# An mLSTM and channel-mix block: the state product behind the scores, then v, then the k transposes

**Profiler page.** How to read it: one execution, slowest core, us unless ns; L and a number is a source line. 1 busy time by engine, 2 the same in 40 slices (tenths; PEclk the granted TensorE clock), 3 DMA queues, 4 the chain that set the end, 5 groups by cost and what they waited for, 6 DMA issues and landing times.

```text
span 1680.3 us, 37020 instructions
## 1 busy us (share of the span) xinstructions
PE 1636.9 (97%) x12792; PEld 1458.7 (87%) x12792; DVE 1264.2 (75%) x2833; ACT 754.0 (45%) x1793; POOL 1030.5 (61%) x1506
## 2 busy tenths in 40 slices
PE   7899999999999999999999999999999999999996
PEld 5788888988889888888988889898888998888995
DVE  4587777787777787777787777788777778777774
ACT  3444345444445444444544444534444544434541
POOL 6175656675656666556666565666565667565665
PEclk9999999999999999999999999999999999999998
DMA  7101111101111101111101111101111110111110
GB/s 235 33 23 48 44 51 50 35 25 47 44 50 50 38 22 50 47 44 50 50 14 45 47 44 50 51 26 34 47 44 50 50 35 25 47 44 51 51 31 22
DMA packets 112396, 77.61 MB, mean 46 GB/s; under 512 B 7904, under 2 KB 108640, under 8 KB 112368
## 3 DMA queue, kind: packets, MB, share of 16 engines
q1 hardware_dynamic: 109904, 77.26, 16.0%
q10 hardware_dynamic: 2464, 0.01, 0.1%
HBM read 68.33 MB, written 8.91 MB: 46 GB/s over the span
## 4 chain that ended last, share of the span: by engine, by line
PE 81%; DVE 9%; issue 4%; DMA 1%; ACT 1%; POOL 1%; SPq 0%; POOLq 0%; ACTq 0%; DVEq 0%
PE ring L751 13%; PE ring L753 11%; PE ring L752 11%; PE ring L829 9%; PE ring L831 8%; PE ring L830 8%; PE num_ps L874 5%; PE sc_ps L845 4%; PE num_ps L867 3%; PE ring L854 2%; DVE mixed_lo L1338 2%; PE ring L745 2%; PE sc_ps L884 2%; DVE mixed L1327 2%; PE ring L895 1%
## 5 line engine op out<-in xcount | busy, mean ns | idle before, releaser
L1120 ACT ACTIVATE k_w<-sr 128x512 f32<-128x512 f32 x64 | 40.2, 629 | 325.7 <-DVE sr L1429 325.7
L1195 POOL TENSOR_TENSOR sr<-sr,mhg_all 128x512 f32<-128x512 f32 x64 | 82.1, 1283 | 147.7 <-DVE sk L1444 147.7
L1189 POOL TENSOR_SCALAR_AFFINE_SELECT dec<-dec 128x1024 f32<-128x1024 f32 x64 | 70.5, 1102 | 153.2 <-ACT dec L1112 153.1
L1112 ACT ACTIVATE dec<-dec,cols_aw 128x128 f32<-128x128 f32 x512 | 153.2, 395 | 0.0
L751 PE MATMUL ring<-xc_hi,wk_hi 128*128 128x256 f32 x512 | 148.0, 289 | 0.0
L753 PE MATMUL ring<-xc_hi,wq_lo 128*128 128x256 f32 x512 | 144.9, 283 | 0.0
L752 PE MATMUL ring<-xc_lo,wk_hi 128*128 128x256 f32 x512 | 144.8, 283 | 0.0
L751 PE MATMUL ring<-xc_hi,wq_hi 128*128 128x256 f32 x512 | 144.8, 283 | 0.0
L752 PE MATMUL ring<-xc_lo,wq_hi 128*128 128x256 f32 x512 | 144.8, 283 | 0.0
L753 PE MATMUL ring<-xc_hi,wk_lo 128*128 128x256 f32 x512 | 144.7, 283 | 0.0
L1181 POOL TENSOR_TENSOR base<-base,xa 128x512 f32<-128x512 f32 x32 | 41.5, 1297 | 152.1 <-DVE xa L1409 152.1
(11 more groups left out here) (246 smaller groups left out, 5654.1 us busy)
## 6 DMA issues: line engine op xcount, KB each, us to landing
dec<-row_scratch SPq DMA_DIRECT2D x128, 256.0 KB, 4.1
g_all<-row_scratch SPq DMA_DIRECT2D x64, 256.0 KB, 3.9
xin<-in_L_attn_x_dram SPq DMA_DIRECT2D x32, 256.0 KB, 2.7
out_dram<-base SPq DMA_DIRECT2D x64, 128.0 KB, 1.9
stage<-in_L_attn_W_q_dram SPq DMA_DIRECT2D x1, 1024.0 KB, 7.3
stage<-in_L_attn_W_k_dram SPq DMA_DIRECT2D x1, 1024.0 KB, 9.9
stage<-in_L_attn_W_v_dram SPq DMA_DIRECT2D x1, 1024.0 KB, 6.7
stage<-in_L_attn_W_o_dram SPq DMA_DIRECT2D x1, 1024.0 KB, 8.9
```

Of the source, the lines that this page charges most:

```text
L1112: ins = nc.scalar.activation(dec[c][:, j, i, :], dec[c][:, j, i, :], ACT.Exp, scale=-1.0, bias=cols_aw[:, c, hd:hd + 1])
L1189: nc.gpsimd.affine_select(out=d, in_=d, compare_op=ALU.is_ge, fill=0.0, base=0, pattern=[[0, H], [1, T]], channel_multiplier=-1).then_inc( ...
L1195: nc.gpsimd.tensor_tensor(sr[c][:], sr[c][:], mhg_all[:], ALU.mult).then_inc(gain_ready, 1)
```

**Old kernel.**

| | before |
|---|---|
| median of 3 runs | 1682.38 us (1681.27 to 1684.53) |
| profiled execution | 1682.08 us, span 1680.3 us, granted clock 0.993 |
| TensorE matmul / weight load busy | 1636.9 us (97%) / 1458.7 us (87%) |
| VectorE / ScalarE / GpSimd busy | 1264.2 (75%) / 754.0 (45%) / 1030.5 us (61%) |
| chain that ended last | TensorE 81%, VectorE 9%, issue 4% |
| longest waits of TensorE matmuls, in all | L751 for ScalarE's kact 12.3 us (15 times), L895 for hid 7.6 us (2 times) |

**Task.**

```python
xn = layernorm(xn); x_t = xn @ W_up_l.T; r_t = xn @ W_up_r.T
x_c = silu(conv4(x_t)); x_skip = x_c @ W_skip.T
q, k = x_c @ W_q.T, x_c @ W_k.T / 8          # 8 heads of 64
v, o = x_t @ W_v.T, sigmoid(x_t @ W_o.T)
# per token and head, with soft-capped gates and a running maximum m:
c = fe * c + ie * outer(v, k);  n = fe * n + ie * k
h = (c @ q) / max(sum(n * q), 1)
out = ((headnorm(o * h) + x_skip) * silu(r_t)) @ W_down.T + x
```

**Change tried.** On TensorE the numerators are split in two functions. The product with the state is issued right behind the scores, then v, then the k transposes, then the product of weighed scores and v. In the second tile of a half the next x is transposed before the scores. The ring's order of uses is changed to match. VectorE's order changes in the second tile alone: the low half of the next x first, then the copy of v, the weighting of k and the mixing.

```diff
-        out += [(p, h, 0) for p in ("r", "skip", "kt", "v")]
-        out += [(p, h, 1) for p in ("o", "r", "skip", "kt")]
+        out += [(p, h, 0) for p in ("r", "skip", "v", "kt")]
+        out += [(p, h, 1) for p in ("o", "r", "skip")]
         out += [(p, h + 1, 0) for p in ("xf", "xa")] if front else []
-        out += [("v", h, 1)]
+        out += [(p, h, 1) for p in ("v", "kt")]
...
-            def numerators(kind, b, h, c):
+            def from_state(b, h, c):
...
+            def numerators(kind, b, h, c):
+
                 emptied(kind, b, ("v", h, c))
...
-                        scores(b, h, c)
-                        k_tokens(kind, b, h, c)
                         if c == 1 and front:
                             transposes_x(kind, b, h + 1, n + 1)
+                        scores(b, h, c)
+                        from_state(b, h, c)
                         tokens(kind, b, h, c, "v", xa_t[h], wv, KD)
+                        k_tokens(kind, b, h, c)
                         numerators(kind, b, h, c)
...
                             weigh_scores(b, h, 1)
-                            k_weighted(kind, b, h, 1)
-                            v_copy(kind, b, h, 1)
                             if front:
                                 x_low(kind, b, h + 1, n + 1, h2)
+                            v_copy(kind, b, h, 1)
+                            k_weighted(kind, b, h, 1)
+                            if front:
                                 mix(kind, b, h + 1, n + 1, h2)
```

**Outcome.** New time over old: 1.0213, so slower.

The changed kernel takes 1717.98 us (1716.15 to 1719.9, 5 runs) against 1682.17 us before; the ratio is 1.0213, with a 95% interval of 1.0199 to 1.0227. That is slower by 36 us, inside the range of the prediction and above its 1709 us.

What follows compares the result with a forecast made beforehand. TensorE was taken to bound the kernel; 0.59 us idle per tile less the matmul-shape saving left 0.4 to 0.45 us, times 64, 26 to 29 us: 1709 us forecast, range 1695 to 1720 us.

Steps and rivals of the forecast that it cites:

- The copy of v: Before the weighted product: the k transposes, 0.41 us, don't cover the copy of v; TensorE idles 0.59 us per tile.
- The wait for the decayed q: First tile: the state product needs the decayed q right behind the scores; lateness may cost a few microseconds in all.
- The second tile: VectorE's mixing of the next x comes later by the same amount, absorbing nothing; net loss 0.4 to 0.45 us per tile.
- The change of matmul shape: TensorE, per tile: one change fewer into and out of 64-row matmuls saves about 0.1 us entering, as much again leaving.

**Why the prediction was right in direction and range, and which terms were off.**

**The main cause.** Moving the state product from behind v to behind the scores costs 46 us: with it put back behind v and the k transposes in both tiles, and all else as changed, the kernel took 1672.1 us against 1718.0. Of the 46 us, 29 come from the first tiles of the halves (with it put back there alone the kernel took 1688.3 us) and 17 from the second. In the first tile it leaves TensorE with two stops. It waits for the copy of v, which the state product used to hide, and for the decayed q, which the state product now needs right behind the scores. With constants read in place of the copied v the kernel took 1693.4 us, with q taken undecayed in the first tile 1698.9 us, and with both 1677.0 us, just under the 1680.0 us that the kernel before took beside it, and 5 us above the kernel with the state product put back.

**The copy of v: right, for the first tile.** The prediction worked out that the k transposes, 0.41 us, are too short to cover the copy and its hand-over, that the weighted product would start 1.26 us after the last v matmul, and that 0.59 us per tile would be idle. In the changed trace it starts 1.26 us after it (809.84 to 811.10), and with constants in place of the copied v the stretch from the k transposes to the weighted product falls from 1.02 to 0.44 us, by 0.58.

**The wait for the decayed q: the step that was mis-sized.** The prediction read one tile of the kernel before, where the decayed q was finished 1.06 us after the scores began, just when they ended, and put the cost at "a few microseconds in all". Taking q undecayed, without this wait, gave back 18.5 us. Over 30 halves of the trace of before, the decayed q ends 1.37 us after the start of the scores on the mean, and between 0.86 and 2.09 us; the tile that was read is an early one. The scores let the state product start 1.00 us after their own start, so 0.37 us was missing on the mean and another 0.15 us for the hand-over, 0.52 us in each of 32 halves: 17 us. That could have been read ahead, from more than one half. It is also why transfers went from 1% to 17% of the chain that ended last (with q undecayed they hold 1% again): from the gates' matmuls to the decayed q runs a sequence of scans, exponentials and two transfers in series, 22.0 us before and 22.1 us after, while TensorE's own way from those matmuls to the scores takes 20.6 us in both.

**The second tile: right in sign, wrong in the way.** The prediction charged it the same 0.4 to 0.45 us of idle time. There the idle time before the weighted product is no loss of its own: with constants in place of the copied v it was gone, and the convolution behind it waited longer by the same amount, 0.57 us against 0.58. What paces this stretch is VectorE's work from the copy of v on. It runs without a break to the silu of the convolution, ScalarE's `kact` follows, and the down projection starts 11.5 us after the start of the copy before the change and 11.2 us after it; in all the kernels measured it is 11.1 to 11.5 us. So what counts in the second tile is when v is finished. The state product ahead of v takes 0.93 us (821.22 to 822.15), and the copy of v starts 3.63 us after the scores; with the state product behind the k transposes it starts 3.00 us after them, 0.63 us sooner, 20 us in 32 halves. Putting the state product back in the second tile too, after the first, gave 0.99%, 17 us, more (1688.3 to 1672.1 us). Giving the convolution a bank that is emptied earlier only moved the wait to the down projection, and the kernel took 1714.1 us.

**The change of matmul shape: the allowance held, somewhat low.** The prediction allowed 0.2 us per tile for one change fewer into 64-row matmuls and out of them. Unhindered, scores to weighted product in the first tile take 3.86 us in the new order (1.00, 0.94, 1.50 and 0.44 us, rounded, in the kernel with both waits taken away), against 4.15 us before (1.09, 0.41, 1.57 and 1.08 us): 0.28 us saved, about 9 us over 32 halves. The Trainium skill, page "TensorEngine Tiling (Array Packing)", section "Key Properties", says that changing the tiling mode drains TensorE. The trace fits this, without showing a drain as such: the scores take 1.00 us when 64-row matmuls follow them and 1.09 us when 128-row ones do.

**What gave time back.** The rest of the change, which the prediction gave no value of its own, is a gain of about 10 us: v ahead of the k transposes, the next x transposed ahead of the scores, VectorE's order and the ring's, with the state product behind the k transposes, took 1672.1 us, a ratio of 0.9941 to the kernel before. In that kernel the stretch to the down projection is 0.49 us shorter (2.01 to 1.52). So the account is 46 us lost by the place of the state product, 10 us won by the rest, 36 us measured. The prediction's 26 to 29 us were 13 to 14 us for the first tiles, which cost 29, as much for the second tiles, which cost 17, and nothing for the rest; the few microseconds for the decayed q stood outside the sum. Two misses of opposite sign partly cancel in it: without the 10 us the time would have been about 1728 us, above the 1720 us at which the range ended, so that the time came to lie inside the range is in part luck. Which of the four parts of the rest brings the 10 us was not tried.

**What to carry to other kernels.**

When an in-order engine hands a result to another and needs it back, what stands in between must cover the other's work and both hand-overs, here 1.03 us from the first matmul behind v to the weighted product (810.07 to 811.10): 1.04 us of state product did, 0.41 us of transposes didn't, and moving the longer one away for a cleaner order of shapes cost more than the shapes gave. Before an operation is moved ahead, read when its other operands are ready over all repetitions, not in one: here the decayed q was ready between 0.86 and 2.09 us after the scores began, and the mean alone made 17 us. And a bubble is only a loss where nothing behind it waits for a slower chain; with the wait for v taken away, the same 0.58 us came back in full in the first tile and not at all in the second.

**What the runs showed that was not expected.**

The scores and the state product gain from standing together, both of them: the scores went from 1.09 to 1.00 us and the state product from 1.04 to 0.94 us in the second tile, with not an instruction of them changed, and back to 1.09 and 1.04 us when the state product was put behind the k transposes again. The hand-over from VectorE's end to TensorE's start was 0.14 and 0.15 us at both new stops. The Trainium skill, page "Perfetto Trace Analysis", section "Optimization Strategy", says that the same gap repeating on the engine that should be saturated can mean that SBUF or PSUM has no room for the next tile. The convolution's wait for its bank looks like that, 0.44 us per half; with a bank emptied earlier the wait only moved on, and the half went from 51.25 to 51.16 us, so here the buffer was where a late chain showed itself, and not the cause.
